# Moving GpSimd's weight split and the residual's selection out of a quantised stage, and folding a column scale into the next smoothing

## The chip, the cores and the metric

One Trainium2 chip, eight cores. Each core runs the same program: a batch row goes to two cores, each of which gives one half of its 512 tokens. The metric is the device time of the slowest core in microseconds; lower is better.

## What is computed

The reference is a decoder layer on x of shape (4, 512, 512): two retention blocks with a feed-forward part each, then a quantised expert, then a gated MLP with one routed and eight shared chunks. The change touches the quantised expert, which is run on each batch row:

```python
def _smooth_quant_linear(x, w):
    amax_x = max(abs(x), axis=0); amax_w = max(abs(w), axis=0)
    s = maximum(sqrt(maximum(amax_x, EPS) / maximum(amax_w, EPS)), EPS)
    xs, ws = x / s, w * s
    x_scale = maximum(max(abs(xs), axis=-1), EPS) / 127   # one for each row
    w_scale = maximum(max(abs(ws), axis=-1), EPS) / 127   # one for each output column
    x_q, w_q = clip(round(xs / x_scale)), clip(round(ws / w_scale))
    return x_q @ w_q.T * x_scale * w_scale.T

h = _smooth_quant_linear(layernorm(x), guw)     # 512 columns: 256 gate, 256 up
a = silu(gate) * up
x = x + _smooth_quant_linear(a, dw)             # 512 columns
```

## The kernel before

The program is written out by hand: each engine has its own instruction stream in the order of the code, and semaphores tie them together. Matmuls of f32 data are done as three products of a high and a low part, so each weight chunk is split into two parts as it comes in: ScalarE and VectorE split one half of its columns (`split_in` of each), GpSimd the other half (`split_in` of GpSimd, L1517 for the high part, L1540 for the low). The SP queue issues the loads of the chunks in order (`load_in`, `load_out`), each one waiting until both splits of an earlier chunk are done.

The quantised stage stands between the last feed-forward item and the MLP. For the first product (`quant_first`): the rows of x are normalised and turned, their column maxima give the smoothing scale s, q_sT holds x/s turned, it is turned back (banks 2, 3, 6, 7), row maxima are taken, ScalarE rounds by adding a magic number (L955), GpSimd and VectorE subtract it again (L1618, L1359), TensorE turns the whole numbers and VectorE clips them (L1362). The weights go the same way: L1614, L1355, ScalarE's rounding L959, GpSimd's L1621 for tiles 0 and 1, VectorE's L1365 for tiles 2 and 3, transposes L657, clips L1368. TensorE multiplies (L666), VectorE dequantises each 128 rows with the row scale and with `q_row` (L1377), a row of 512 column scales that TensorE spreads over the partitions (`scale_row`, L617) and ScalarE copies (L962). ScalarE takes the silu of the gate columns, VectorE multiplies by the up columns (L1381). `quant_second` does the same on half of the tokens with K = 256.

`keep_running` (L595) issues matmuls whose results nobody reads. The MLP needs X2, the core's own half of the residual: ScalarE scales X's first half by own[:, 0] (L952, within `quant_first`) and VectorE adds the second half times own[:, 1] (L1371, between the last clip and the first dequantisation). GpSimd's split of MLP chunk 1 stands between its L1621 and the second `quant_root`:

```python
            for t in range(2):
                pool.wait_ge(s["qw_round"], t + 1)
                pool.tensor_tensor(q_wint[:, t, :], ...)
            split_in(WEIGHT_CHUNKS + 1)
            quant_root(2, QI // P)
```

Of the kernel before, what the change touches and what calls it, by code (L numbers as in the profile page):

```python
# [64 lines left out]
qs_max qs_ratio qs_root qs_s qs_rs  # L65
# [3 lines left out]
x2_first x2_picked x2_added x2_added_pool m_rows m_turned m_hi m_low  # L69
# [5 lines left out]
def decoder_kernel(nc, x, wa_attn, wb_attn, wa_ffn, wb_ffn, params, b2, consts, decay,  # L75
# [6 lines left out]
    with ExitStack() as ctx:  # L82
# [226 lines left out]
        def _(pe):  # L309
# [304 lines left out]
            def scale_row(o):  # L614

                for t in range(TT):
                    mm = pe.matmul(o[:, t * P:(t + 1) * P], qs[:, WS, t:t + 1].to_broadcast([P, P]), ident[:, :], start=True, stop=True)  # L617
                mm.then_inc(s["qr_row"], 1)

            def quant_first():  # L620
# [28 lines left out]
                scale_row(bank[6])  # L649
# [20 lines left out]
            def quant_second():  # L670
# [32 lines left out]
                scale_row(bank[6])  # L703
# [91 lines left out]
        def _(act):  # L795
# [148 lines left out]
            def quant_first():  # L944
                act.wait_ge(s["qs_rs"], 1)
                for k in range(2):
                    act.activation(q_sT[:, k, :], bank[QUANT_BANKS[k]][:, :], ACT.Copy,
                                   scale=qs[:, RS, k:k + 1]).then_inc(s["qx_scaled"], 1)

                act.wait_ge(s["masks_loaded"], 16 * MASKS)  # L950
                act.wait_ge(s["ln_low"], KT // 2 * 4 * LAYERS)
                act.activation(X2[:, :, :], X[:, 0:HT, :], ACT.Copy, scale=own[:, 0:1]).then_inc(s["x2_first"], 1)  # L952
                act.wait_ge(s["qx_recip"], 1)
                for t in range(TT):
                    act.activation(q_x[:, t, :], bank[BACK_BANKS[t]][:, :], ACT.Identity, scale=qs[:, XR, t:t + 1],  # L955
                                   bias=magic[:, 0:1]).then_inc(s["qx_round"], 1)
                act.wait_ge(s["qw_recip"], 1)
                for t in range(TT):
                    act.activation(qw_rows[1][:, t, :], bank[QUANT_BANKS[t]][:, :], ACT.Identity, scale=qs[:, WR, t:t + 1],  # L959
                                   bias=magic[:, 0:1]).then_inc(s["qw_round"], 1)  # L960
                act.wait_ge(s["qr_row"], 1)
                act.activation(q_row, bank[6][:, :], ACT.Copy).then_inc(s["qr_copied"], 1)  # L962
                for t in range(TT):
                    act.wait_ge(s["q_deq"], t + 1)
                    act.activation(q_x[:, t, 0:QI], q_h[:, t, 0:QI], ACT.Silu).then_inc(s["q_silu"], 1)
# [32 lines left out]
            act.activation(R[:, 0, :, :], Rraw[:, :, :], ACT.Copy).then_inc(s["r_hi"], 1)  # L998
            quant_first()
# [21 lines left out]
        def _(dve):  # L1021
# [295 lines left out]
            def smoothing_ratio(st):  # L1317

                K, at_ = (KT, 0) if st == 1 else (QI // P, KT)
                dve.wait_ge(s["qn_max"], 2 * KT + (0 if st == 1 else 2))  # L1320
                dve.tensor_tensor(qs[:, AX_, 0:K], qmax[:, 0, 0:K], qmax[:, 1, 0:K], ALU.max).then_inc(s["qs_max"], 1)
                dve.wait_ge(s["qs_max"], st)
                dve.scalar_tensor_tensor(out=qs[:, RA, 0:K], in0=qs[:, AX_, 0:K], scalar=QEPS, in1=qw_inv[:, at_:at_ + K],
                                         op0=ALU.max, op1=ALU.mult).then_inc(s["qs_ratio"], 1)

            def smoothing(st):

                K = KT if st == 1 else QI // P
                dve.wait_ge(s["qs_root"], st)
                dve.tensor_scalar(qs[:, S_, 0:K], qs[:, RT, 0:K], QEPS, None, ALU.max).then_inc(s["qs_s"], 1)  # L1330
                dve.wait_ge(s["qs_s"], st)
                dve.reciprocal(qs[:, RS, 0:K], qs[:, S_, 0:K]).then_inc(s["qs_rs"], 1)
# [8 lines left out]
            def quant_first():  # L1341
# [15 lines left out]
                for t in range(2, TT):  # L1357
                    dve.wait_ge(s["qx_round"], t + 1)
                    dve.tensor_scalar(q_xint[:, t, :], q_x[:, t, :], MAGIC, None, ALU.subtract).then_inc(s["qx_int"], 1)  # L1359
                for kp in range(2):  # L1360
                    dve.wait_ge(s["qx_turned"], kp + 1)
                    dve.tensor_scalar(q_xT[:, 2 * kp:2 * kp + 2, :], tiles(bank[2 + kp].bitcast(bf16)[:, :], 2), QMAX, -QMAX, ALU.min, ALU.max).then_inc(s["qx_clip"], 1)  # L1362
                for t in range(2, TT):
                    dve.wait_ge(s["qw_round"], t + 1)
                    dve.tensor_scalar(q_wint[:, t, :], qw_rows[1][:, t, :], MAGIC, None, ALU.subtract).then_inc(s["qw_int"], 1)  # L1365
                for kp in range(2):
# [3 lines left out]
                dve.wait_ge(s["x2_first"], 1)  # L1370
                dve.scalar_tensor_tensor(out=X2[:, :, :], in0=X[:, HT:TT, :], scalar=own[:, 1:2], in1=X2[:, :, :],  # L1371
                                         op0=ALU.mult, op1=ALU.add).then_inc(s["x2_picked"], 1)
                dve.wait_ge(s["qr_copied"], 1)
                for t in range(TT + 1):
                    if t < TT:
                        dve.wait_ge(s["q_out"], t + 1)
                        dve.scalar_tensor_tensor(out=q_h[:, t, :], in0=bank[2 + t][:, :], scalar=qs[:, XS, t:t + 1], in1=q_row,  # L1377
                                                 op0=ALU.mult, op1=ALU.mult).then_inc(s["q_deq"], 1)
                    if t:
                        dve.wait_ge(s["q_silu"], t)  # L1380
                        dve.tensor_tensor(q_x[:, t - 1, 0:QI], q_x[:, t - 1, 0:QI], q_h[:, t - 1, QI:QO], ALU.mult).then_inc(s["q_act"], 1)  # L1381

            def quant_second():
# [25 lines left out]
                for j in range(2):  # L1409
                    dve.wait_ge(*((s["qw_round_dve"], 2) if j else (s["qw_round"], TT + 2)))  # L1410
# [101 lines left out]
        def _(pool):  # L1512
# [90 lines left out]
            for l in range(LAYERS):  # L1603
                for i in range(NI):
                    attn_item(l, i)
                for i in range(NI):
                    ffn_item(l, i)
            for t in range(HT):
# [13 lines left out]
            split_in(WEIGHT_CHUNKS + 1)  # L1622
# [78 lines left out]
```

## Time and profile before

| | us |
|---|---|
| median of 3 runs | 534.59 (534.18 to 534.74) |
| the profiled execution | 534.28 |
| its span on core 3, the slowest | 532.4 |
| spans of the eight cores | 530.6 to 532.4 |
| TensorE busy, share of the span | 92% |
| VectorE, GpSimd, ScalarE busy | 69%, 45%, 39% |

The rows name engines PE (TensorE), DVE (VectorE), ACT (ScalarE), POOL (GpSimd) and SP. Starts are in us from the start of the span. Tiles carry the name of the memory area that they lie in: `quant_area_attn` holds the rounded rows and weights, `quant_area_h` the whole numbers, `x_affine` is X2, `resid` is X, `hidden` is also `q_row`. A timeline row with x2 merges instructions that follow each other. What stands in brackets is the engine's idle time ahead of the row and what ended it.

### The profile page before, as it was taken

The numbers are of one execution on the slowest core, as the hardware profiler recorded it, in microseconds if no ns is written. First come the engines' busy times: TensorE is split into PE (matmuls) and PEld (weight loads), VectorE is DVE, ScalarE is ACT, GpSimd is POOL, SyncE is SP. The second block draws the span as 40 slices with busy tenths as digits, with TensorE's granted clock in tenths as the row PEclk, the third lists the DMA queues.
The fourth block names the chain that finished last, engine by engine and source line by source line (L and its number), as shares of the span: only waits on it lengthen the run. The fifth ranks groups of instructions, "written<-read, shape, count | busy, mean of one in ns | idle before, by whom it ended". The sixth has DMA issues, their size and how long they took to land.

```text
span 532.4 us, 8721 instructions; the slowest of 8 cores (530.6 to 532.4 us)
## 1 busy us (share of the span) xinstructions
PE 490.5 (92%) x3480; PEld 439.8 (83%) x3480; DVE 366.0 (69%) x566; ACT 205.2 (39%) x391; POOL 242.3 (45%) x181
## 2 busy tenths in 40 slices
PE   0589999999999999999999999999997788999997
PEld 0588999888899988989998889999975445999996
DVE  4777766669656266667666696496566985699883
ACT  1254544463433133444445634153221641342320
POOL 2632662683363264226726733632514601565751
PEclk9999999999999999999999999999999899899999
DMA  7602200524223020013006382212020010045421
GB/s 221 201 2 97 103 1 9 228 81 156 82 79 100 21 79 1 1 71 125 4 4 235 117 298 100 80 70 89 12 96 14 19 61 2 7 164 187 195 82 41
DMA packets 10344, 47.07 MB, mean 88 GB/s; under 512 B 1728, under 2 KB 2112, under 8 KB 5952
## 3 DMA queue, kind: packets, MB, share of 16 engines
q1 hardware_dynamic: 10016, 46.42, 24.6%
q8 instruction: 28, 0.46, 0.4%
q10 hardware_dynamic: 288, 0.09, 0.1%
q14 instruction: 12, 0.10, 0.1%
HBM read 45.99 MB, written 0.52 MB: 87 GB/s over the span
## 4 chain that ended last, share of the span: by engine, by line
PE 70%; DVE 10%; POOL 8%; issue 7%; ACT 4%; DMA 1%; SPq 0%; POOLq 0%; ACTq 0%; DVEq 0%
PE bank L195 21%; PE bank L197 20%; PE bank L196 20%; PE bank L433 2%; PE bank L390 2%; POOL w_in L1540 1%; POOL ffn_hidden L1517 1%; POOL w_in L1517 1%; DMA resid<-x_rows_dram 1%; DVE x_rows L1068 1%; POOL rstd L1526 1%; DVE stats L1055 1%; DVE w_in L1029 1%; PE bank L417 1%; POOL w_in L1531 1%
## 5 line engine op out<-in xcount | busy, mean ns | idle before, releaser
L195 PE MATMUL bank<-x_turned,w_in 128*128 128x256 f32 x528 | 151.8, 287 | 0.4 <-issue 0.4
L196 PE MATMUL bank<-x_turned,w_in 128*128 128x256 f32 x528 | 150.0, 284 | 0.0
L197 PE MATMUL bank<-x_turned,w_in 128*128 128x256 f32 x528 | 149.9, 284 | 0.0
L195 PEld LDWEIGHTS bank<-x_turned,w_in 128*128 128x128 f32 x528 | 101.8, 193 | 2.5 <-ACT x_turned L1004 0.9
L196 PEld LDWEIGHTS bank<-x_turned,w_in 128*128 128x128 f32 x528 | 101.8, 193 | 0.9
L1517 POOL TENSOR_TENSOR ffn_hidden<-hidden,one 128x512 fp32r<-128x512 f32 x41 | 49.8, 1217 | 115.1 <-ACT hidden L924 77.3
L197 PEld LDWEIGHTS bank<-x_turned,w_in 128*128 128x128 f32 x528 | 101.8, 193 | 0.0
L1029 DVE TENSOR_TENSOR ffn_hidden<-hidden,ffn_hidden 128x512 fp32r<-128x512 f32 x41 | 53.8, 1321 | 47.7 <-POOL ffn_hidden L1517 47.7
L1540 POOL TENSOR_TENSOR w_in<-raw_in,w_in 128x1024 fp32r<-128x1024 f32 x25 | 64.6, 2582 | 2.0
L195 PE MATMUL bank<-w_out,ffn_hidden 128*128 128x512 f32 x164 | 64.7, 394 | 0.0
L196 PE MATMUL bank<-w_out,ffn_hidden 128*128 128x512 f32 x164 | 64.1, 391 | 0.0
L197 PE MATMUL bank<-w_out,ffn_hidden 128*128 128x512 f32 x164 | 63.9, 390 | 0.0
L924 ACT ACTIVATE hidden<-bank,params 128x256 f32<-128x256 f32 x64 | 30.2, 473 | 73.1 <-PE bank L197 73.1
L1517 POOL TENSOR_TENSOR w_in<-raw_in,one 128x1024 fp32r<-128x1024 f32 x25 | 47.5, 1900 | 3.2 <-DVE x_turned L1029 3.2
L1029 DVE TENSOR_TENSOR w_in<-raw_in,w_in 128x1024 fp32r<-128x1024 f32 x23 | 46.0, 1999 | 1.0 <-ACT w_in L804 0.8
L195 PE MATMUL bank<-w_in,x_turned 128*128 128x256 f32 x128 | 38.4, 300 | 4.3 <-DVE x_turned L1029 4.1
L1029 DVE TENSOR_TENSOR w_out<-raw_out,w_out 128x1024 fp32r<-128x1024 f32 (+2 forms) x27 | 37.6, 1391 | 4.5 <-ACT w_out L810 4.4
L810 ACT ACTIVATE w_out<-raw_out 128x1024 fp32r<-128x1024 f32 (+2 forms) x25 | 30.0, 1200 | 27.1 <-PE bank L197 27.1
L196 PE MATMUL bank<-w_in,x_turned 128*128 128x256 f32 x128 | 36.9, 288 | 0.0
L197 PE MATMUL bank<-w_in,x_turned 128*128 128x256 f32 x128 | 36.8, 288 | 0.0
L1526 POOL TENSOR_TENSOR rstd<-var_eps,minus_half 128x2 f32<-128x2 f32 (+1 forms) x17 | 11.6, 685 | 55.0 <-DVE var_eps L1063 54.8
L197 PEld LDWEIGHTS bank<-w_out,ffn_hidden 128*128 128x128 f32 x164 | 30.8, 188 | 6.7
(201 smaller groups left out, 928.1 us busy)
## 6 DMA issues: line engine op xcount, KB each, us to landing
raw_in<-wa_mlp_dram SPq DMA_DIRECT2D x9, 1024.0 KB, 6.7
raw_in<-wa_attn_dram SPq DMA_DIRECT2D x8, 1024.0 KB, 5.8
raw_in<-wa_ffn_dram SPq DMA_DIRECT2D x8, 1024.0 KB, 8.5
raw_out<-wb_ffn_dram SPq DMA_DIRECT2D x8, 1024.0 KB, 5.8
raw_out<-wb_mlp_dram SPq DMA_DIRECT2D x9, 512.0 KB, 4.6
raw_out<-wb_attn_dram SPq DMA_DIRECT2D x8, 256.0 KB, 3.5
quant_area_attn<-quant_w_dram SPq DMA_DIRECT2D x1, 1024.0 KB, 6.7
quant_area_attn<-x_rows_dram SPq DMA_DIRECT2D x1, 1024.0 KB, 11.7
```

Source lines behind the costliest of these rows:

```text
L195: pe.matmul(out_, wh, vh, start=start, stop=False)
L196: pe.matmul(out_, wh, vl, start=False, stop=False)
L197: return pe.matmul(out_, wl, vh, start=False, stop=stop)
L390: mm = pe.matmul(bank[2 + r][:, j * HALF:HALF + j * P], kT[rows, n % 2, kp, keys], qT[rows, n % 2, qp, rest], start=(kp, qp) == (0, 0), st ...
L417: mm = pe.matmul(o[:, rest], vH[:, n % 2, t, r, :, :].rearrange("p s n -> p (s n)"), S_diag[:, r, 0, cols], start=t == 0 and h == 0, stop= ...
L433: mm = pe.matmul(bank[5][:, at_:at_ + HEAD], yT[:, r, t * P:(t + 1) * P], centre[:, :], start=True, stop=True)
L810: act.activation(WB[:, g % 2, 0, 0:n], rawB[:, g % 2, 0:n], ACT.Copy).then_inc(s["wb_hi"], 1)
L924: act.activation(hid[:, ft, :], bank[ft][:, 0:HALF], ACT.Gelu_apprx_tanh, bias=b1[:, l * CHUNKS + c, ft:ft + 1]).then_inc(s["f_gelu"], 1)
L1029: return dve.tensor_tensor(dst, full, f(hi), ALU.subtract)
L1517: return pool.tensor_tensor(hi, full, one[:, 0:1].to_broadcast([P, n]), ALU.mult)
L1526: pool.tensor_tensor(rstd[:, cols], ve[:, cols], mhalf[:, cols], ALU.pow).then_inc(s["norm_pow"], 1)
L1540: pool.tensor_tensor(WA[:, g % 2, 1, 0:WSPLIT], rawA[:, g % 2, 0:WSPLIT], f(WA[:, g % 2, 0, 0:WSPLIT]), ALU.subtract).then_inc(s["wa_lo_po ...
```

## The change

- GpSimd's split of MLP chunk 1 stands ahead of all its work of the quantised stage, right behind the last feed-forward item.
- X2 is made in another way: ScalarE's scaling of the first half stands ahead of `quant_first`; ScalarE scales the second half into the free half of q_sT after the turning back; GpSimd adds the two behind VectorE's last subtraction of the magic number. VectorE's instruction is gone.
- ScalarE rounds three tiles of the weights, VectorE the fourth, from the bank.
- The scale row of the first product has the 256 gate columns only. The up columns' scale isn't applied to h: the product with the gate takes it unscaled from the bank, times the row scale. Columns of the activations are thus too large by a factor 1/w_scale, and the second smoothing puts it in: their column maxima are multiplied by it ahead of the ratio (`qs_up`), and the reciprocal of s is multiplied by it behind (`qs_inverse`).

```diff
-            def scale_row(o):
-                for t in range(TT):
+            def scale_row(o, part):
+                for t in part:
...
-                scale_row(bank[6])
+                scale_row(bank[6], range(QI // P))
...
-                act.wait_ge(s["masks_loaded"], 16 * MASKS)
-                act.wait_ge(s["ln_low"], KT // 2 * 4 * LAYERS)
-                act.activation(X2[:, :, :], X[:, 0:HT, :], ACT.Copy, scale=own[:, 0:1]).then_inc(s["x2_first"], 1)
+                act.wait_ge(s["qx_back"], TT)
+                act.activation(q_sT[:, HT:TT, :], X[:, HT:TT, :], ACT.Copy, scale=own[:, 1:2]).then_inc(s["x2_second"], 1)
...
-                for t in range(TT):
+                for t in range(TT - 1):
                     act.activation(qw_rows[1][:, t, :], bank[QUANT_BANKS[t]][:, :], ACT.Identity, scale=qs[:, WR, t:t + 1],
...
-                act.activation(q_row, bank[6][:, :], ACT.Copy).then_inc(s["qr_copied"], 1)
+                act.activation(q_row[:, 0:QI], bank[6][:, 0:QI], ACT.Copy).then_inc(s["qr_copied"], 1)
...
+            act.wait_ge(s["ln_low"], KT // 2 * 4 * LAYERS)
+            act.wait_ge(s["qn_rows"], 1)
+            act.activation(X2[:, :, :], X[:, 0:HT, :], ACT.Copy, scale=own[:, 0:1]).then_inc(s["x2_first"], 1)
             quant_first()
...
+                if st == 2:
+                    dve.tensor_tensor(qs[:, AX_, 0:K], qs[:, AX_, 0:K], qs[:, WS, K:2 * K], ALU.mult).then_inc(s["qs_up"], 1)
+                    dve.wait_ge(s["qs_up"], 1)
...
-                dve.reciprocal(qs[:, RS, 0:K], qs[:, S_, 0:K]).then_inc(s["qs_rs"], 1)
+                ins = dve.reciprocal(qs[:, RS, 0:K], qs[:, S_, 0:K])
+                if st == 2:
+                    ins.then_inc(s["qs_inverse"], 1)
+                    dve.wait_ge(s["qs_inverse"], 1)
+                    ins = dve.tensor_tensor(qs[:, RS, 0:K], qs[:, RS, 0:K], qs[:, WS, K:2 * K], ALU.mult)
+                ins.then_inc(s["qs_rs"], 1)
...
+                dve.wait_ge(s["qw_recip"], 1)
+                dve.tensor_scalar(qw_rows[1][:, TT - 1, :], bank[QUANT_BANKS[TT - 1]][:, :], qs[:, WR, TT - 1:TT], MAGIC,
+                                  ALU.mult, ALU.add).then_inc(s["qw_round_dve"], 1)
...
-                    dve.wait_ge(s["qw_round"], t + 1)
+                    dve.wait_ge(*((s["qw_round_dve"], 1) if t == TT - 1 else (s["qw_round"], t + 1)))
...
-                dve.wait_ge(s["x2_first"], 1)
-                dve.scalar_tensor_tensor(out=X2[:, :, :], in0=X[:, HT:TT, :], scalar=own[:, 1:2], in1=X2[:, :, :],
-                                         op0=ALU.mult, op1=ALU.add).then_inc(s["x2_picked"], 1)
...
-                        dve.scalar_tensor_tensor(out=q_h[:, t, :], in0=bank[2 + t][:, :], scalar=qs[:, XS, t:t + 1], in1=q_row,
-                                                 op0=ALU.mult, op1=ALU.mult).then_inc(s["q_deq"], 1)
+                        dve.scalar_tensor_tensor(out=q_h[:, t, 0:QI], in0=bank[2 + t][:, 0:QI], scalar=qs[:, XS, t:t + 1],
+                                                 in1=q_row[:, 0:QI], op0=ALU.mult, op1=ALU.mult).then_inc(s["q_deq"], 1)
...
-                        dve.tensor_tensor(q_x[:, t - 1, 0:QI], q_x[:, t - 1, 0:QI], q_h[:, t - 1, QI:QO], ALU.mult).then_inc(s["q_act"], 1)
+                        dve.scalar_tensor_tensor(out=q_x[:, t - 1, 0:QI], in0=bank[1 + t][:, QI:QO], scalar=qs[:, XS, t - 1:t],
+                                                 in1=q_x[:, t - 1, 0:QI], op0=ALU.mult, op1=ALU.mult).then_inc(s["q_act"], 1)
...
+            split_in(WEIGHT_CHUNKS + 1)
             for t in range(HT):
                 norm_pow("qn", 1 + t, (t,))
...
-            split_in(WEIGHT_CHUNKS + 1)
+            pool.wait_ge(s["x2_first"], 1)
+            pool.wait_ge(s["x2_second"], 1)
+            pool.wait_ge(s["qw_int"], 2)
+            pool.tensor_tensor(X2[:, :, :], X2[:, :, :], q_sT[:, HT:TT, :], ALU.add).then_inc(s["x2_picked"], 1)
             quant_root(2, QI // P)
```

## Rows read from the trace of the kernel before

**Rows 1.** Cores: span and mean granted clock.
```profile
core 0: 532.0 us, clock 0.993
...
core 3: 532.4 us, clock 0.993
```

**Rows 2.** Windows, core 3: us, busy by engine (instructions), granted clock, DMA.
```profile
400.00:424.00 24.00, 17.99 (x118) 11.68 (x117) 19.27 (x37) 9.75 (x13) 14.48 (x13) 0.93 0.00 0
424.00:448.00 24.00, 20.06 (x114) 10.58 (x111) 20.38 (x47) 7.22 (x16) 3.32 (x4) 1.00 0.13 45
```

**Rows 3.** Timeline 412 to 424, VectorE, GpSimd, SP: start, us, line, [idle before].
```profile
417.15 1.29 DVE L1362 TENSOR_SCALAR quant_area_h<-bank 128x1024 bf16<-128x1024 bf16 x2 [0.58 <-PE bank L644]
...
417.81 1.04 POOL L1621 TENSOR_TENSOR quant_area_h<-quant_area_attn,magic 128x512 bf16<-128x512 f32 x1
...
418.81 2.07 POOL L1517 TENSOR_TENSOR w_in<-raw_in,one 128x1024 fp32r<-128x1024 f32 x1
...
420.96 2.41 POOL L1540 TENSOR_TENSOR w_in<-raw_in,w_in 128x1024 fp32r<-128x1024 f32 x1
...
421.54 1.29 DVE L1368 TENSOR_SCALAR quant_area_h<-bank 128x1024 bf16<-128x1024 bf16 x2 [0.38 <-PE bank L657]
422.75 1.70 DVE L1371 SCALAR_TENSOR_TENSOR x_affine<-resid,own_half,x_affine 128x1024 f32<-128x1024 f32 x1
...
423.47 0.33 SPq L268 DMA_DIRECT2D raw_in<-wa_mlp_dram  x1
```

**Rows 4.** Line L1365, core 3 and core 0: ns min/median/max, starts.
```profile
L1365 DVE TENSOR_SCALAR quant_area_h<-quant_area_attn x2: 777/1444/2111, 418.4 to 419.1; 128x512 bf16<-128x512 f32 x2
...
L1365 DVE TENSOR_SCALAR quant_area_h<-quant_area_attn x2: 781/1446/2110, 418.0 to 418.7; 128x512 bf16<-128x512 f32 x2
```

**Rows 5.** Timeline 412 to 427, TensorE's matmuls.
```profile
414.30 0.82 PE L595 MATMUL bank<-ident_bf 128*128 128x512 bf16 x3 [2.28 <-ACT quant_area_attn L955]
...
417.12 1.92 PE L617 MATMUL bank<-ident,quant_scales 128*128 128x128 f32 x8
...
418.88 0.81 PE L595 MATMUL bank<-ident_bf 128*128 128x512 bf16 x3
...
419.53 0.83 PE L657 MATMUL bank<-ident_bf,quant_area_h 128*128 128x128 bf16 x12
...
421.22 0.40 PE L657 MATMUL bank<-ident_bf,quant_area_h 128*128 128x128 bf16 x4 [0.86 <-DVE quant_area_h L1365]
...
422.98 3.40 PE L666 MATMUL bank<-quant_area_h 128*128 128x512 bf16 x15 [0.28 <-DVE quant_area_h L1368]
```

**Rows 6.** Windows at the two levels of the clock, core 3, then core 0.
```profile
415.00:418.70 3.70, 3.30 (x24) 2.92 (x23) 3.05 (x8) 3.32 (x5) 2.57 (x3) 0.55 0.00 0
...
456.00:460.00 4.00, 4.00 (x23) 4.00 (x23) 3.93 (x5) 0.13 (x1) 3.92 (x2) 0.57 0.00 0
460.00:464.00 4.00, 4.00 (x35) 4.00 (x34) 2.81 (x3) 2.09 (x3) 0.52 (x1) 1.00 0.00 0
...
418.00:419.00 1.00, 1.00 (x6) 0.66 (x6) 1.00 (x3) 0.57 (x2) 1.00 (x2) 0.50 0.00 0
```

**Rows 7.** Timeline 431 to 432, the second smoothing.
```profile
431.17 0.17 DVE L1330 TENSOR_SCALAR quant_scales<-quant_scales 128x2 f32<-128x2 f32 x1
431.37 0.17 DVE L1332 RECIPROCAL quant_scales<-quant_scales 128x2 f32<-128x2 f32 x1
...
431.63 0.91 ACT L975 ACTIVATE quant_area_xt<-quant_area_xt,quant_scales 128x256 f32<-128x256 f32 x2 [1.64 <-DVE quant_scales L1332]
```

**Rows 8.** Timeline, the last turn of the gated rows.
```profile
428.85 0.38 PE L677 MATMUL bank<-ident,quant_area_attn 128*128 128x128 f32 x2
```

**Rows 9.** Timeline 374 to 395: GpSimd beside VectorE, and TensorE ahead of its last item.
```profile
377.80 1.89 POOL L1517 TENSOR_TENSOR w_in<-raw_in,one 128x1024 fp32r<-128x1024 f32 x1
...
377.88 2.37 DVE L1029 TENSOR_TENSOR ffn_hidden<-hidden,ffn_hidden 128x512 fp32r<-128x512 f32 x1 [2.19 <-POOL ffn_hidden L1517]
...
388.02 1.11 POOL L1517 TENSOR_TENSOR ffn_hidden<-hidden,one 128x512 fp32r<-128x512 f32 x1 [0.53 <-ACT hidden L924]
...
394.52 0.39 PE L197 MATMUL bank<-w_out,ffn_hidden 128*128 128x512 f32 x1
```

**Rows 10.** Groups by shape, 399 to 448: busy us, mean ns.
```profile
L1377 DVE SCALAR_TENSOR_TENSOR quant_area_xt<-bank,quant_scales,hidden 128x512 f32<-128x512 f32 x4 | 2.9, 738 | 0.0
...
L952 ACT ACTIVATE x_affine<-resid,own_half 128x1024 f32<-128x1024 f32 x1 | 1.1, 1147 | 0.0
...
L1359 DVE TENSOR_SCALAR quant_area_h<-quant_area_attn 128x512 bf16<-128x512 f32 x2 | 0.7, 407 | 0.0
```

More of the change, by code:

```diff
@@ L64 @@
 qw_turned qw_copied qw_max qw_floor qw_inverse
-qs_max qs_ratio qs_root qs_s qs_rs
+qs_max qs_up qs_ratio qs_root qs_s qs_inverse qs_rs
 qx_scaled qx_scaled_dve qx_back qx_max qx_scale qx_recip qx_round qx_int qx_int_pool qx_turned qx_clip
@@ L68 @@
 qr_row qr_copied q_out q_deq q_silu q_act q_turned2 q_first q_picked
-x2_first x2_picked x2_added x2_added_pool m_rows m_turned m_hi m_low
+x2_first x2_second x2_picked x2_added x2_added_pool m_rows m_turned m_hi m_low
 m_gate m_up m_silu m_prod m_ghi m_glow m_out m_routed m_final
@@ L702, in quant_second @@
                 pe.wait_ge(s["qw_scale"], 2)
-                scale_row(bank[6])
+                scale_row(bank[6], range(TT))
                 for t in range(TT):
@@ L1409, in quant_second @@
                 for j in range(2):
-                    dve.wait_ge(*((s["qw_round_dve"], 2) if j else (s["qw_round"], TT + 2)))
+                    dve.wait_ge(*((s["qw_round_dve"], 3) if j else (s["qw_round"], TT + 1)))
                     dve.tensor_scalar(q_wint[:, 2 * j:2 * j + 2, 0:QI], qw_rows[2][:, 2 * j:2 * j + 2, :], MAGIC, None, ALU.subtract).then_inc(s["qw_int"], 1)
```

## The prediction, made before the changed kernel ran

> **What bounds the kernel now.** I read the cores first, then the windows by stage, the timeline of the quantised stage on all engines, and the granted clock in narrow windows. All eight cores do the same work; core 3 has the longest span, 532.4 us [rows 1], and everything below is read there. The profiled execution took 534.28 us, so 1.9 us lie around the span. The median of the runs is 534.59, 0.3 above this execution.
>
> TensorE is busy nearly all the time outside the quantised stage and is the bound there. In the quantised stage (about 400 to 448 us) it is busy 18.0 and 20.1 us of two stretches of 24, with warming matmuls counted in [rows 2]: the stage is one chain through VectorE, ScalarE, GpSimd and TensorE, and a microsecond taken off that chain is a microsecond for the kernel, because the next stage is bound by TensorE and starts when the chain ends. So only two questions matter: where does the edited work lie on the chain, and what is late next?
>
> In the first quantised product the chain is: ScalarE rounds the weight rows, GpSimd and VectorE take the magic number off (two tiles each), TensorE turns them, VectorE clips, TensorE multiplies. VectorE's two subtractions (L1365) took 0.78 and 2.11 us [rows 4], where the same shape took 0.41 at L1359 [rows 10]. The reader is to see in [rows 3] what ran beside them: the first was issued at 418.36 while GpSimd's subtraction ran from 417.81 to 418.85, and was over at 419.14. The second, from 419.05, ended at 421.16, right behind GpSimd's rounding of the MLP weights (418.81, 2.07 us, so 420.88). Then TensorE's last four transposes wait until 421.22, 0.86 us idle [rows 5].
>
> **GpSimd's MLP split goes ahead of the stage.** It is two instructions, 2.07 and 2.41 us [rows 3], and they move to GpSimd's idle time behind the last hidden rounding, which ends at 389.13 [rows 9]. What they hit there is VectorE's last two subtractions for the hidden activations. Precedent: at 377.80 GpSimd's rounding took 1.89 us and VectorE's subtraction beside it 2.37 us, ending at 380.25, so 0.56 behind it [rows 9]. Here: the waiting first subtraction 0.55, GpSimd's rounding 1.9, the second 0.55, over at about 392.1; if GpSimd's subtraction (2.4) also gets ahead, 394.5. TensorE needs both when it passes to the last item, its 25th matmul of a row of 48, at 394.64: the row at 394.52 is the last before it [rows 9]. Cost 0, at most 0.3. One transfer also moves: the input chunk whose issue waited for this split until 423.47 [rows 3] goes out at about 397.7 behind the output chunk; the MLP reads it 60 us later, so 0.
>
> What it gives: VectorE's second subtraction takes 0.41 rather than 2.11, so it is ready 1.70 us earlier, at 419.46, and TensorE could start the last four transposes at 419.52.
>
> **The shorter scale row, and TensorE.** TensorE is then late next. It turns the scale row in 8 small matmuls from 417.12, runs 3 warming matmuls from 418.88, and starts the weights' transposes at 419.53; twelve starts are 0.66 us [rows 5]. The clock was 1.2 GHz here: 0.55 mean from 415.0 to 418.7 [rows 6]. Four of the eight scale matmuls go, 4 x 0.22 = 0.88 us ((418.88 - 417.12)/8). The warming ones then start at 418.0, two of them at the low clock, and end issue at about 419.0; twelve transposes bring the last four to 419.67. That is 1.55 us before 421.22, not 1.70. On core 0 the low stretch lasts beyond 419 [rows 6], and the same sum gives 419.7 against 420.8, where its long subtraction ended (418.7 + 2.11 [rows 4]), 1.1 us; but its span is 0.4 shorter [rows 1], so core 3 and core 0 come out alike. I take 1.5 for the slowest core.
>
> **One rounding moves from ScalarE to VectorE.** It reads a bank, 128x512: 0.74 us by L1377 [rows 10]. VectorE had 0.58 us idle just ahead of its clip at 417.15, waiting for TensorE [rows 3], and instructions overlap at their ends by some 0.08, so the clip moves by about 0.0 to 0.1. ScalarE's rounding of the third tile ends before 418.1. Cost 0.
>
> **The residual's selection.** VectorE's instruction at 422.75, 1.70 us [rows 3], goes; it ended at 424.45 and held the first dequantisation back. In its place ScalarE has two scalings of 1.15 us [rows 10], one before 400 where it is idle, one at about 410.2 where it waits until 412.8; and GpSimd one addition of about 2.4 us (as the 128x1024 subtraction at 420.96), which waits for both of VectorE's subtractions, so runs from about 419.5 to 421.9. Beside it stand VectorE's clips from 419.9. The clips at 421.54 ran beside that GpSimd subtraction in 1.29 for two, as the two at 417.15 did: not held. Cost 0; if they were held, up to 2.4.
>
> Taking it away gives little by itself: TensorE's 16 products from 422.98 take 3.45 us whatever VectorE does, and then it issues 2 warming matmuls and 2 transposes per tile, 0.65 us each, which would bring the last turn to 428.81; it started at 428.85 [rows 8]. So 0.04.
>
> **Half the dequantisation.** VectorE's four go from 128x512 (0.74) to 128x256, and the products with the gate now read a bank. At 0.4 to 0.5 each they keep ahead of TensorE's 0.65 per tile and 0.9 per product. Cost 0, gain 0; if the bank read cost as much as a whole row did, 0.3 on the last tile.
>
> **What is added on the chain.** Two dependent 128x2 multiplications, one ahead of the ratio, one behind the reciprocal. Neighbouring dependent ones start 0.20 us apart (431.17, 431.37) and ScalarE waits for the reciprocal until 431.63 [rows 7]. Nothing hides them: the wider selection in between ends before GpSimd's root. 2 x 0.20 = 0.40, between 0.34 and 0.5.
>
> **Sum.** -1.5 - 0.04 + 0.4 = -1.14, so about 533.15 for an execution like the profiled one, and 533.45 against the median. I say 533.4. Bounds: -1.70 - 0.04 + 0.34 = -1.4 where TensorE never binds; -1.0 + 0.5 + 0.3 = -0.2 where the low clock covers all of 417 to 420 and the small costs are at their tops. Own range 533.0 to 534.4.
>
> **The clock.** Two stretches at 1.2 GHz matter. The first follows 2.28 us in which TensorE is idle until 414.30, waiting for ScalarE [rows 5], and the change leaves that wait. The second, 456.3 to 459.7, starts at the end of 24 router matmuls of 8 columns each: 23 matmuls in the 4 us from 456 at 0.57, 35 in the next 4 at 1.00 [rows 6]. It costs (35-23)/35 x 4 = 1.4 us, and the router moves by only 1.1 us, so I expect it again.
>
> **Rivals.**
> - *GpSimd's new addition takes the place of the old stall.* It runs 2.4 us from 419.5, ahead of VectorE's clips. If they wait for it, TensorE's products start 2.1 to 2.4 us later than I say: -1.14 + 2.4 = +1.3, 535.9 against the median. It decides from a wait of 2.2 us. Against it: the clips at 421.54 beside the same kind of instruction. The Trainium skill's page "SBUF — State Buffer" (Who interferes with whom) has a rule for who is held: a VectorE instruction in a 2-port mode or with two SBUF inputs shares an exclusive port pair with GpSimd, and whichever comes first keeps it to its end. By it L1365's stall is explained (the trace agrees, 2.11 against 0.41 us), and a clip in a 2-port mode would be held here, which gives the 535.9 of this rival; by the row of 421.54 the clips are not such a case, and the sum stays 533.4.
> - *A further low stretch.* TensorE's idle time before ScalarE's scaling in the second product grows from 0.8 to 1.2 us, and another 1.4 lies behind it. A stretch at 1.2 GHz at 435 or in the MLP costs 1.4 to 1.7: about +0.4, 535.0. For it: the first stretch came so. The skill's page "TensorE: Matmul & The Clock Gate" (What's actually happening) states that low activity brings the lower clock back; by that it could come here too, and the trace shows it at 415 and 456, not at 435.
> - *A low stretch fewer*, with the router at another place: -1.14 - 1.4, 532.0.
> - *The gain stays too small to see*: TensorE at the low clock behind the shorter wait, the small costs at their tops. -0.2 to -0.9, 534.1. For it: on core 0 it is 0.4 less.
>
> **How the numbers follow.** A difference under 0.2% (1.07 us) can't be told from none. Chances: my forecast 0.46, and as its sum lies near 1.07, 0.40 of it count as faster and 0.06 as same; too small 0.24; further low stretch 0.12 (0.09 same, 0.03 slower); a stretch fewer 0.08; the new addition holds VectorE 0.10 (slower 0.08, same 0.02). Faster 0.40 + 0.08 = 0.48; same 0.06 + 0.24 + 0.09 + 0.02 = 0.41; slower 0.11. The range 532.5 to 535.0 leaves out the addition and most of the stretch fewer.
>
> **What would show it.** VectorE's two subtractions at 0.8 and 0.4 us, none of GpSimd's two weight instructions between 412 and 424, last transposes about 1.5 us earlier, clips at 0.68 each beside the addition, the scaling after the second reciprocal only 1.1 us earlier. Wrong would be: the clips over 1 us, TensorE idle ahead of the last item at 394.6, or a low clock in another place.

## The result and the profile after

The changed kernel takes 533.36 us (median of its runs), the kernel before 534.59 in the same series. The ratio is 0.9979 with a 95% interval of 0.9972 to 0.9985, so the change makes the kernel 1.1 us faster (0.0021 x 534.59), between 0.8 and 1.5. (Three of its 21 executions and two of the 21 before fell into a slower state with a lower clock on one half of the chip, and ratio and interval leave them out.) The profiled execution took 533.1 us; its slowest core is core 5.

Cores of the kernel after: span and mean granted clock, the answer to [rows 1].

```profile
core 0: 530.2 us, clock 0.990
core 1: 529.0 us, clock 0.996
...
core 5: 531.2 us, clock 0.994
core 6: 528.2 us, clock 1.000
```

Timeline of the kernel after, core 5, 412 to 421, the answer to [rows 3, 5]: start, us, engine and line, idle time before.

```profile
415.82 0.66 PE L617 MATMUL bank<-ident,quant_scales 128*128 128x128 f32 x4
...
416.32 0.81 PE L595 MATMUL bank<-ident_bf 128*128 128x512 bf16 x3
...
417.30 1.12 DVE L1378 TENSOR_SCALAR quant_area_h<-quant_area_attn 128x512 bf16<-128x512 f32 x2
...
417.87 1.02 PE L657 MATMUL bank<-ident_bf,quant_area_h 128*128 128x128 bf16 x12 [0.51 <-POOL quant_area_h L1633]
418.60 2.35 POOL L1637 TENSOR_TENSOR x_affine<-x_affine,quant_area_xt 128x1024 f32<-128x1024 f32 x1 [0.79 <-DVE quant_area_h L1378]
...
418.81 1.29 DVE L1381 TENSOR_SCALAR quant_area_h<-bank 128x1024 bf16<-128x1024 bf16 x2 [0.38 <-PE bank L657]
...
420.24 3.61 PE L666 MATMUL bank<-quant_area_h 128*128 128x512 bf16 x16 [0.28 <-DVE quant_area_h L1381]
```

The reader is to see three things. No weight instruction of GpSimd is left here. The wait of 0.86 us ahead of the last transposes [rows 5] is gone: the last four follow in the row of twelve, and the longest wait among the weights' transposes is now 0.51 us, for GpSimd's second subtraction. And GpSimd's new addition (418.60 to 420.95) runs beside both clips, which take 1.29 us for two, as in [rows 3] without it.

Line L1378, the answer to [rows 4]: ns min/median/max. The second subtraction takes 414 ns where it took 2111.

```profile
L1378 DVE TENSOR_SCALAR quant_area_h<-quant_area_attn x2: 414/602/790, 417.3 to 418.0; 128x512 bf16<-128x512 f32 x2
```

Windows of the kernel after, core 5: us, busy us and instructions of PE, PEld, DVE, ACT and POOL, granted clock, DMA share, GB/s. They answer to [rows 2, 6].

```profile
400.00:424.00 24.00, 18.17 (x122) 10.74 (x121) 18.65 (x43) 10.13 (x15) 12.26 (x11) 1.00 0.12 28
...
415.00:418.70 3.70, 3.03 (x33) 2.07 (x32) 3.43 (x7) 3.59 (x5) 2.14 (x3) 1.00 0.00 0
...
453.00:460.00 7.00, 7.00 (x36) 7.00 (x37) 6.76 (x7) 0.84 (x2) 4.69 (x3) 0.53 0.00 0
```

Core 5 had the stage at the full clock, and then a stretch of nearly 7 us at 1.2 GHz behind the router, where [rows 6] had 3.4. The cores differ now, and each must be read. All distances are measured from the first smoothing's reciprocal, and "low from 9.1" means a stretch at 1.2 GHz that starts 9.1 us behind it: the stage, up to the MLP's first matmul, and the rest of the kernel, up to its end.

| in the profiled execution, us | before, all 8 cores | after: 5, 6 (full clock), 0 (low stretch from 7.7) | after: 4, 7 (low from 8.1, 8.5) | after: 1, 2, 3 (low from 9.1 to 9.3) |
|---|---|---|---|---|
| last four weight transposes | 14.0 | 12.3 | 12.5, 12.7 | 13.0 |
| last turn of the gated rows | 21.63 | 19.89 | 20.1, 20.3 | 20.6 |
| ScalarE's second scaling | 24.41 | 23.07 | 23.3, 23.4 | 23.8 |
| whole stage | 40.83 | 39.12 | 39.31, 39.51 | 39.79 to 39.84 |
| low stretch behind the router | 3.4 us | 6.8 on 5, none on 6, 3.4 on 0 | 3.4 | none |
| reciprocal to end | 125.2 to 125.35 | 125.0, 122.0, 123.5 | 123.7, 123.9 | 122.7 to 122.8 |

Before, the stage took 40.83 us on every core although each had a low stretch, from 8.0 to 9.2 us. VectorE's wait was set by GpSimd's instruction, which took the same time on every core wherever the low clock lay (VectorE's second subtraction 2.109 to 2.111 us on all eight), and the slow matmuls lay under it. Now they are on the path where they come late. And the last row shows how little one profiled execution says of the gain: core 5, the slowest, won only 0.2 us behind the reciprocal, core 6 won 3.2. The 1.2 us by which its span is shorter than core 3's before is for the most part ahead of the stage (406.2 against 407.2 us to the reciprocal), a part that the change leaves alone and that differs between cores anyway. The gain is what the ratio of the runs says.

The second smoothing and the end of the stage, core 5 after, the answer to [rows 7], with one more product behind:

```profile
428.80 0.17 DVE L1337 RECIPROCAL quant_scales<-quant_scales 128x2 f32<-128x2 f32 x1
429.00 0.16 DVE L1341 TENSOR_TENSOR quant_scales<-quant_scales 128x2 f32<-128x2 f32 x1
...
429.25 0.91 ACT L974 ACTIVATE quant_area_xt<-quant_area_xt,quant_scales 128x256 f32<-128x256 f32 x2 [2.59 <-DVE quant_scales L1341]
...
436.56 1.02 PE L716 MATMUL bank<-quant_area_h 128*128 128x512 bf16 x4
437.26 1.41 DVE L1430 SCALAR_TENSOR_TENSOR quant_area_attn<-bank,quant_scales,hidden 128x512 f32<-128x512 f32 x2 [0.84 <-PE bank L716]
```

The same two steps in the kernel before, core 3. Nothing of this product was edited, and yet the dequantisation starts 1.05 us behind it, and 0.70 after:

```profile
438.94 1.02 PE L716 MATMUL bank<-quant_area_h 128*128 128x512 bf16 x4
...
439.99 1.41 DVE L1419 SCALAR_TENSOR_TENSOR quant_area_attn<-bank,quant_scales,hidden 128x512 f32<-128x512 f32 x2 [1.20 <-PE bank L716]
```

### The profile page after: what moved, and what is told of

Its sections match the earlier page's. It is cut to its first block, busy times and chain, and to the rows that moved or that the text cites. A ratio compares the mean times of both kernels' runs of the same rounds, so it can differ in the third digit from the quotient of the medians.

```text
span 531.2 us, 8717 instructions; the slowest of 8 cores (528.2 to 531.2 us)
## 1 busy us (share of the span) xinstructions
PE 491.5 (93%) x3476; PEld 440.5 (83%) x3476; DVE 364.7 (69%) x568; ACT 205.7 (39%) x391; POOL 245.3 (46%) x182
## 4 chain that ended last, share of the span: by engine, by line
PE 70%; DVE 11%; POOL 7%; issue 7%; ACT 4%; DMA 1%; SPq 0%; POOLq 0%; ACTq 0%; DVEq 0%
PE bank L195 21%; PE bank L197 20%; PE bank L196 20%; PE bank L433 2%; PE bank L390 2%; POOL ffn_hidden L1528 1%; DVE x_rows L1070 1%; POOL w_in L1551 1%; POOL rstd L1537 1%; DVE stats L1057 1%; PE bank L417 1%; POOL w_in L1542 1%; POOL y_rstd L1532 1%; DVE w_in L1031 1%; DMA resid<-x_rows_dram 1%
## 5 line engine op out<-in xcount | busy, mean ns | idle before, releaser
L1031 DVE TENSOR_TENSOR ffn_hidden<-hidden,ffn_hidden 128x512 fp32r<-128x512 f32 x41 | 55.5, 1362 | 47.7 <-POOL ffn_hidden L1528 47.7
L197 PEld LDWEIGHTS bank<-w_out,ffn_hidden 128*128 128x128 f32 x164 | 30.8, 188 | 6.7
L195 PEld LDWEIGHTS bank<-w_out,ffn_hidden 128*128 128x128 f32 x164 | 30.9, 188 | 6.1 <-issue 0.4
```

The costliest lines, as they stand in the source:

```text
L195: pe.matmul(out_, wh, vh, start=start, stop=False)
L197: return pe.matmul(out_, wl, vh, start=False, stop=stop)
L1031: return dve.tensor_tensor(dst, full, f(hi), ALU.subtract)
```

## The experiments

"Stage" is the distance defined above; medians are beside those of the kernel before on the same chip.

**One part alone, and its counterpart.** The first moves only the split in the kernel before:

```diff
+            split_in(WEIGHT_CHUNKS + 1)
             for t in range(HT):
                 norm_pow("qn", 1 + t, (t,))
...
-            split_in(WEIGHT_CHUNKS + 1)
             quant_root(2, QI // P)
```

> The kernel before with one edit: GpSimd's split of MLP chunk 1 goes ahead of the quantised stage. Stage length means from the first smoothing's reciprocal to the MLP's first matmul; it is 40.83 us before and 39.12 to 39.84 in the changed kernel, by core. Theory A (the freed port is the gain): VectorE's second subtraction falls from 2.11 to about 0.4 us, the stage to 39.1 on cores whose clock is full through it and up to 40 or more where the low clock covers the 8 scale matmuls; time about 533.4, as the whole change. Rival B (the shorter scale row and the selection carry a good part): 534.0 or more. Rival C (the early split delays TensorE's last feed-forward item): TensorE idle near 394.6 and no gain.

Measured: 533.49 against 534.33, ratio 0.9988 [0.9978, 0.9998]. By that interval the split alone is worth 0.1 to 1.2 us, which can't be told from the whole change. The stage is 39.06 to 39.08 us on five cores at full clock, 39.12, 39.72 and 40.21 with a low stretch from 6.7, 8.2 and 9.2. So at full clock the split alone gives the stage all that the whole change gives (39.12). Behind the router three cores had the double stretch, and their distance from reciprocal to end was 125.0, which is the 125.2 of before.

The second keeps all of the change but puts the split back, ahead of GpSimd's addition:

```diff
-            split_in(WEIGHT_CHUNKS + 1)
             for t in range(HT):
                 norm_pow("qn", 1 + t, (t,))
...
+            split_in(WEIGHT_CHUNKS + 1)
             pool.wait_ge(s["x2_first"], 1)
```

> The changed kernel with GpSimd's split put back to where it stood (ahead of its new addition). Theory A: the stall returns, 2.1 us for VectorE's second subtraction, and the stage is 40.8 to 40.9 us on every core whatever its clock; time 534.5 to 534.7. Rival B: the rest of the change is worth something by itself, the stage is 40.4 or less, time 534.1 or less. If the new addition, now later and beside the dequantisation, held VectorE, the stage would be over 41.5.

Measured: 534.29 against 534.33, ratio 1.0001 [0.9992, 1.001], and the stage is 40.81 or 40.82 us on all cores: on the five without a low stretch in it, and on the three with one from 8.4 to 9.1. The timeline of this kernel, core 4, one of the five:

```profile
417.78 2.83 DVE L1378 TENSOR_SCALAR quant_area_h<-quant_area_attn 128x512 bf16<-128x512 f32 x2
418.24 2.08 POOL L1528 TENSOR_TENSOR w_in<-raw_in,one 128x1024 fp32r<-128x1024 f32 x1
...
420.66 0.40 PE L657 MATMUL bank<-ident_bf,quant_area_h 128*128 128x128 bf16 x4 [1.64 <-DVE quant_area_h L1378]
...
422.77 2.36 POOL L1637 TENSOR_TENSOR x_affine<-x_affine,quant_area_xt 128x1024 f32<-128x1024 f32 x1
423.56 0.48 DVE L1387 SCALAR_TENSOR_TENSOR quant_area_xt<-bank,quant_scales,hidden 128x256 f32<-128x256 f32 x1 [1.29 <-PE bank L666]
```

The stall is back, 2.83 us for the two, and TensorE waits 1.64 us. That is longer than the 0.86 of [rows 5] because of the clock: where the low stretch comes from 9.1 here, on core 5, the wait is 0.84 us (0.43 in the kernel before with one from 9.05, so the four matmuls fewer shorten TensorE's work there, and nothing comes of it). And the kernel before with two memsets more (below) has all eight scale matmuls and the same 1.64 us on its cores at full clock. Its core 0:

```profile
415.56 1.11 PE L617 MATMUL bank<-ident,quant_scales 128*128 128x128 f32 x8
...
419.93 0.40 PE L657 MATMUL bank<-ident_bf,quant_area_h 128*128 128x128 bf16 x4 [1.64 <-DVE quant_area_h L1367]
```

The shorter scale row is worth nothing while VectorE is late. The addition now lies beside the dequantisation, which takes 0.48 as elsewhere.

**The fold.** One kernel has the change without it (whole scale row, whole dequantisation, no extra multiplications), the other has the kernel before with the fold alone.

```diff
-                scale_row(bank[6], range(QI // P))
+                scale_row(bank[6], range(TT))
...
-                    dve.tensor_tensor(qs[:, AX_, 0:K], qs[:, AX_, 0:K], qs[:, WS, K:2 * K], ALU.mult).then_inc(s["qs_up"], 1)
```

> The changed kernel with the up columns' scale applied as before: 8 scale matmuls, the row of 512, whole dequantisation, no extra multiplications. Theory A: 0.40 us come back behind the second smoothing, the stage is 38.7 us at full clock (39.1 if the pause of 0.35 us ahead of the second dequantisation, which before had and the changed kernel has not, returns); where the clock is low ahead of the weights' transposes, the 8 scale matmuls cost up to 0.9 us, so 39.6 there. Time within 0.3 us of the changed kernel's 533.4. Rival B (the fold is needed for the gain): 534.0 or more. Rival C (the fold only costs): 533.0 or less.

Measured: 533.36 against 534.33, ratio 0.9987 [0.9977, 0.9997]. The stage is 39.08 us at full clock, as with the split alone (39.07), so the selection and the rounding that moved are worth nothing that shows. The 38.7 of the expectation didn't come, as the pause of 0.35 that it names is back. With a low stretch from 9.2 it is 40.23 (40.21 with the split alone), where the change has 39.79 to 39.84: there the fold's four matmuls fewer are worth 0.4.

> The kernel before with the fold of the up columns' scale alone. Theory A: VectorE's stall binds the weights' transposes, so the four scale matmuls saved give nothing, and the two multiplications cost 0.40: stage 41.2 us, or 40.9 if the pause ahead of the second dequantisation is gone as in the changed kernel. Time 534.6 to 535.0. Rival B (half the dequantisation pays): stage under 40.5, time 534.2 or less.

Measured: 534.32 against 534.33, ratio 0.9999 [0.999, 1.0008]; stage 40.81 us. Inside it, ScalarE's scaling starts at 24.75 instead of 24.41, and the last dequantisation at 0.70 behind its product instead of 1.05. The fold costs 0.35 and something gives the same back. The time is 0.3 us below the least that was expected.

**What gives it back.** All kernels with the 0.70 have two more instructions in VectorE's stream ahead of that point. So I put two in, at the head of the stream of the kernel before, 128x2-sized work far from the stage:

```diff
+            for i in (4, 5):
+                dve.memset(rt[:, i, :], 0.0)
             dve.memset(state_sum[:, :, :], 0.0)
```

> The kernel before with two 128x2 memsets more at the head of VectorE's stream and nothing else. Between its wait and the second product's first dequantisation VectorE pauses 0.40 us in the kernel before, with the split alone moved and without the fold (there it is the 571st recorded instruction of VectorE), and 0.05 in the changed kernel, with the split put back and with the fold alone (573rd). Theory P (the pause belongs to a place in the instruction stream): here, at 573, it is gone, products to dequantisation 0.70 us rather than 1.05, stage 40.5 us instead of 40.83. Theory F (it goes with the fold's own data or waits): 1.05 us and 40.83 stay.

Measured in one execution: 534.22 us, and the stage 40.45 to 40.47 us on all cores, 0.37 shorter than 40.83. The two rows of this kernel, core 1:

```profile
439.28 1.02 PE L716 MATMUL bank<-quant_area_h 128*128 128x512 bf16 x4
439.98 1.41 DVE L1421 SCALAR_TENSOR_TENSOR quant_area_attn<-bank,quant_scales,hidden 128x512 f32<-128x512 f32 x2 [0.84 <-PE bank L716]
```

Two more instructions ahead of it in VectorE's stream are enough to end the pause, whatever they compute. The waiting instruction is the 571st recorded one in all kernels with 1.05 (1.07 in one) and the 573rd in all with 0.70. No other place was tried.

Something else moves with it: a transfer of 8 KB on the DMA queue that the profile calls "instruction". DMA queue and kind: packets, MB, share. The kernel before, core 3, 438 to 445 us, then the changed kernel, core 5, 427 to 433:

```profile
q14 instruction: 1, 0.01, 0.5%
```

```profile
q14 instruction: 1, 0.01, 0.5%
```

In the kernels with the pause this transfer starts 0.6 to 0.9 us behind the start of the paused dequantisation (439.99 and 440.6 in the kernel before), in those without it 7.1 to 7.4 us ahead of it (437.26 and 429.8 after), on all eight cores of all thirteen profiled executions. So the pause may belong to the loading of instructions, where VectorE's stream passes from one piece to the next. No experiment here moved that transfer alone, so this isn't shown.

**The scale row off the path.** In the change without the fold, the whole row is turned behind the weights' transposes, in place of three of five warming matmuls:

```diff
+                pe.wait_ge(s["qw_scale"], 1)
+                scale_row(bank[6], range(TT))
+                keep_running(bank[7], 2)
-                keep_running(bank[7], 5)
                 pe.wait_ge(s["qx_clip"], 2)
```

> The changed kernel with the up columns' scale applied as before (no fold), and the whole scale row moved on TensorE behind the weights' transposes, in place of three of five warming matmuls. Theory A: the 8 scale matmuls no longer stand ahead of the transposes, so a low clock costs less, and the 0.40 us of the two multiplications are not paid: stage 39.08 us at full clock (38.7 if the pause isn't there) and 39.5 or less with the low clock late in the stage, against 39.84 in the changed kernel and 40.2 without the fold. Time 533.1, up to 0.4 under the changed kernel. Rival: ScalarE's copy of the row comes too late for the first dequantisation and the stage grows by 0.3 us or more.

Measured: 533.64 against 534.52, ratio 0.9981 [0.9971, 0.9991]. The stage is 39.08 to 39.10, and 39.24 with a low stretch from 8.9. So 0.15 is lost to it, where the change without the fold loses 0.98 to one from 8.8 (40.06): the small matmuls ahead of the transposes are what the low clock stretched. The whole time can't be told from that of the change; 533.1 was expected, 0.5 us less.

**The first low stretch.** TensorE's warming matmuls start at ScalarE's first tile instead of the second, five instead of three:

```diff
+                pe.wait_ge(s["qx_round"], 1)
+                keep_running(bank[2], 5)
                 pe.wait_ge(s["qx_round"], 2)
-                keep_running(bank[2], 3)
```

> The changed kernel with five warming matmuls instead of three while ScalarE rounds the rows of x, the first of them issued after ScalarE's first tile instead of its second, so that TensorE is idle 1.6 us rather than 2.3. Theory K (that idle time brings the first low stretch): fewer cores or none show 1.2 GHz at 8 to 9 us behind the reciprocal, the stage is 39.12 on those; the time falls by 0 to 0.3 us. Rival: the stretch stays as it is.

Measured: 532.89 against 534.52, ratio 0.9974 [0.9963, 0.9986]; the stage is 39.10 to 39.13 on all eight cores, and none has a low stretch in it. The low stretch isn't on every core of an unchanged kernel either, so this is to be read beside the others: in the ten profiled executions that leave the wait at 2.28 us, two to eight of the eight cores have it, 43 of 80 in all; with the earlier warming matmuls, here and in the last two kernels below, none of 24. The time alone (0.9974 against the change's 0.9979) tells nothing. Timeline and windows of this kernel, core 3:

```profile
413.78 1.25 PE L595 MATMUL bank<-ident_bf 128*128 128x512 bf16 x5 [1.61 <-ACT quant_area_attn L955]
```

```profile
411.00:415.00 4.00, 2.39 (x16) 1.25 (x15) 3.93 (x9) 2.54 (x5) 1.66 (x3) 1.00 0.00 0
415.00:418.70 3.70, 2.87 (x28) 1.82 (x27) 3.63 (x9) 3.30 (x7) 2.57 (x3) 1.00 0.00 0
```

The idle time ahead of them falls from 2.28 [rows 5] to 1.61 us, and the granted clock stays at 1.00. Behind the router three cores still have 3.4 us at 1.2 GHz.

**The second low stretch.** The router's 24 matmuls of 8 columns are issued in two halves, ahead of and behind the up part of the first MLP chunk:

```diff
                 for r, signal in enumerate(("m_gate", "m_up")):
+                    if j == 0 and r == 1:
+                        route((0,))
...
-                    route()
+                    route((1,))
```

> The changed kernel with the router's 24 matmuls of 8 columns in two halves of 12, one ahead of the first MLP chunk's up part and one behind it, instead of all behind it. Theory K (the second low stretch is brought by 24 narrow matmuls on end): no core shows a stretch at 1.2 GHz around 47 to 51 us behind the first reciprocal, the MLP takes 82.9 us on every core, where it now takes 84.4 on most and 85.9 on the worst; the slowest core loses 1.5 to 3 us, time 531.5 to 532.2. Rival: the stretch comes anyway, elsewhere or from the stage's own gaps, and the time stays at 533.4.

Measured: 532.32 against 534.52, ratio 0.9965 [0.9952, 0.9978]. Windows of this kernel, core 5, over the stretch that had a clock of 0.53 above:

```profile
452.00:456.00 4.00, 4.00 (x36) 4.00 (x36) 2.47 (x2) 2.01 (x2) 2.85 (x2) 1.00 0.00 0
456.00:460.00 4.00, 4.00 (x33) 3.87 (x32) 3.93 (x7) 2.56 (x4) 2.77 (x2) 1.00 0.00 0
```

No core shows the second low stretch, nor does any in the last kernel below; with the router's matmuls in one run it is there on 54 of 88 cores in eleven profiled executions. From the MLP's first matmul to its end it is 83.7 us on all cores; in the changed kernel 82.9 (no low stretch), 84.4 (one) or 85.9 (a double one). So a stretch costs 1.5 us and a double one 3.0, and the split router has a price of 0.8, some 0.35 of it at the second chunk's output and the rest spread over later chunks. Where that comes from stays open. From reciprocal to end it is 122.8 to 123.6 on all cores, and the 125.0 is gone. The expectation had no such price (82.9, and 532.2 at most). The interval overlaps that of the change, 0.9972 to 0.9985; the last two kernels below compare the same edit on one chip.

**The change again, and all together.** The changed kernel was run once more as it is, on the chip of the next two.

> The changed kernel itself, for comparison on this chip: about 533.3 us, stage 39.12 to 39.84 us by core, the MLP 82.9 us on cores whose clock is full around the router and 84.4 on the others.

Measured: 533.66 against 534.50, ratio 0.9984 [0.9974, 0.9994]; stage 39.11 to 39.85.

The next is the late scale row, the earlier warming matmuls and the two memsets, without the fold:

> The changed kernel without the fold, the scale row behind the weights' transposes, five warming matmuls in ScalarE's wait, and two 128x2 memsets more at the head of VectorE's stream. Theory: port stall, fold cost, low clock in the stage and pause are all gone, stage 38.75 us on every core against 39.12 to 39.84; the router's low stretch stays. Time 532.6, 0.4 to 0.8 under the changed kernel. If the pause belonged to the fold after all, 39.1.

Measured: 533.16 against 534.50, ratio 0.9974 [0.9964, 0.9985]; the stage is 38.72 to 38.75 us on all cores. That is 0.40 below the change's best, the price of the fold's multiplications once the pause is out of the way by other means, and 0.36 below the late scale row without the two memsets (39.09). But in the profiled execution core 0 drew the double stretch behind the router (86.1 us) and was the slowest. The time expected was 532.6, 0.6 less; five of the eight cores had a stretch at 1.2 GHz behind the router.

The last adds the split router to it:

> As the one before, and the router's matmuls in two halves. Theory: stage 38.75 us and no stretch at 1.2 GHz before the end on any core; the MLP takes 83.7 us as in the run with the halves alone. Time 531.9, 1.4 us under the changed kernel and 2.6 under the kernel before. Rival: with the stage shorter, something else in it turns the clock down, 532.5 or more.

Measured: 532.08 against 534.50, ratio 0.996 [0.9947, 0.9972]; stage 38.72 to 38.74, MLP 83.7, reciprocal to end 122.4 to 122.6 on all eight cores where it was 125.2. On the same chip it is 1.58 us below the changed kernel, and 1.08 below the one before, from which only the router differs. The changed kernel's interval on this chip (0.9974 to 0.9994) lies apart from this one; that of the one before (0.9964 to 0.9985) reaches into it, and so does that of the split router alone (0.9952 to 0.9978, another chip). So it has the lowest median here, 0.2 above the 531.9 expected, but isn't shown to be faster than the split router alone. Windows, core 1, its slowest core (531.0, of which 408.5 lie ahead of the reciprocal, where core 2 has 405.7; that spread no experiment here touched):

```profile
415.00:419.00 4.00, 3.29 (x24) 1.45 (x24) 3.93 (x9) 3.62 (x6) 2.87 (x3) 1.00 0.00 0
...
456.00:460.00 4.00, 4.00 (x36) 4.00 (x35) 3.49 (x5) 1.84 (x3) 3.92 (x3) 1.00 0.00 0
```

## Why the prediction was right, and where it missed

The time (533.4 predicted, 533.36 measured) and the direction came out, by these terms:

- **The split moved.** Right: the second subtraction takes 0.414 us (0.41 predicted), and its stall is the whole gain of the stage: the split alone gives 1.76 us, and with the split back nothing is left (40.82). The early place cost nothing: TensorE passes to the last item without a gap.

The early place in the kernel after, core 5, the answer to [rows 9]:

```profile
387.11 3.83 DVE L1031 TENSOR_TENSOR ffn_hidden<-hidden,ffn_hidden 128x512 fp32r<-128x512 f32 x2
...
388.05 2.34 POOL L1528 TENSOR_TENSOR w_in<-raw_in,one 128x1024 fp32r<-128x1024 f32 x1
...
393.70 0.39 PE L195 MATMUL bank<-w_out,ffn_hidden 128*128 128x512 f32 x1
...
396.76 0.34 SPq L268 DMA_DIRECT2D raw_in<-wa_mlp_dram  x1
```

VectorE's two subtractions are over at 390.94. This trace runs 1.04 us ahead of the one before here, so the predicted 392.1 is 391.06 in its time, and TensorE's need is at 393.6. The input chunk goes out at 396.76, and nothing waits for it.
- **TensorE late next.** Missed on the core that was the slowest, right where the low clock comes late. On cores 5, 6 and 0 TensorE isn't late: the last four transposes start at 12.30, 0.06 behind VectorE's second subtraction, and at full clock they start there in every kernel with the split moved, with eight scale matmuls, four, or none ahead of them. The gain there is the full 1.70 of the stall, which the prediction had as its bound and not as its sum. With a low stretch from 9.1 or later TensorE is late and the gain is 1.0, between them 1.3 and 1.5. The arithmetic itself holds: for a low stretch as on core 3 before (from 8.2) it put the transposes at 12.44, and with one from 8.1 they came at 12.5; for core 0's (from 8.9) it had a gain of 1.1, and the second run of the change has 1.1 with one from 8.85. The failed step is that the place of the low stretch was taken from the trace of before as given; it is another one in each execution, and on some cores there is none.
- **The turn, the rounding, the selection, half the dequantisation.** Right in size: 19.89 against 21.63 is the transposes' 1.70 and 0.04 more. But the split alone has the same 19.89 with the selection still on VectorE, so the 0.04 isn't what the selection gave back; the selection and the rounding together don't show (39.08 against 39.07).
- **The two multiplications.** Right: the turn gained 1.74, the scaling 1.34, so they cost 0.40 (0.40 predicted).
- **Missed: the pause at the last dequantisation.** The sum had no term of -0.35 behind the scaling. It came as a side effect of two more instructions in VectorE's stream, shown by the two memsets, with the fold away (40.46 for 40.83, 38.73 for 39.09). For a core at full clock the terms are -1.70 - 0.04 + 0.40 - 0.35 = -1.69, measured 39.12 - 40.83 = -1.71; with a late low stretch -1.0 - 0.04 + 0.40 - 0.35 = -0.99, measured 39.84 - 40.83 = -0.99.
- **Missed: the second low stretch "again".** Its price was right (1.5 us, predicted 1.4), but it neither came on every core nor kept its length. After, three cores had it once, one had it twice as long, four not at all; and the kernel before with the fold alone, whose stage is as long as before, had it on four of eight (reciprocal to end 123.7 or 125.2). The time is that of the slowest of eight cores, so the cores without it give nothing, and a double stretch takes back 1.5.
- **The sum** was -1.14, and the kernel gained 1.1 [0.8, 1.5]. That it came out so close is in part luck: -0.35 was missing from it, the 1.5 stood for gains of 1.0 to 1.7, and the stage's gain reaches the time only as far as the clock behind it lets it.

**The rivals.** The new addition doesn't hold the clips (1.29 us beside it, and 0.48 each beside the dequantisation). The Trainium skill's page "SBUF — State Buffer" (Who interferes with whom) ties the exclusive port pair to VectorE instructions in a 2-port mode or with two SBUF inputs. The trace agrees for the subtractions, which read and write SBUF (2.11 us beside GpSimd's split, 0.41 without it); the clips, which read a bank, aren't held, so they are not such a case. A further low stretch at 435 didn't come; the double one behind the router came nearest to that rival. A stretch fewer came on some cores and not on the one that set the time. "Too small to see" had its mechanism right (TensorE at the low clock behind the shorter wait, -0.99 on cores 1 to 3), and the kernel's gain of 1.1 lies beyond its bound of 0.9, though the interval, from 0.8, reaches into it.

The Trainium skill's page "TensorE: Matmul & The Clock Gate" (What's actually happening) sets the clock by how busy TensorE has been recently. For the first stretch the trace agrees: 0.67 us less idle time, and it is gone on all cores. The second follows a stretch that the profile calls busy throughout, with matmuls of 8 columns, and halving their run removes it.

## What to carry to other kernels

When a stall that another engine imposes is removed, look at what it hid: here its fixed length covered TensorE's low clock, and with it gone the stage gains 1.7 us on one core and 1.0 on the next. Read such a gain on every core, since the slowest one is the time, and read the clock behind the stage too: here splitting the router's run of small matmuls took 1.08 us off on one chip, about as much as the change (532.08 against 533.16). And before a sum of tenths is trusted, put a harmless instruction or two into the stream and see whether a wait elsewhere moves; here one of 0.35 us did.

## What the runs showed of the hardware that was not expected

- A dequantisation on VectorE starts 0.70 or 1.05 us behind TensorE's product: 1.05 (1.07 in one kernel) where it is the 571st recorded instruction of VectorE, 0.70 where two more stand ahead of it. An 8 KB transfer of the queue "instruction" lies behind that point in the first case and 7 us ahead of it in the second.
- 24 matmuls of 8 columns in a row, which show as a busy TensorE, were followed on some cores by 3.4 us at 1.2 GHz, on others by 6.8, on others by none, in one and the same execution; twelve and twelve, with 3 us of 256-column matmuls between them, were not followed by it on any of the eight cores in either of two kernels.
- GpSimd's rounding of 128x1024 holds VectorE's SBUF-to-SBUF subtraction (2.11 us for 0.41), while its 128x1024 addition beside clips and dequantisations that read a bank costs those nothing.
